# Mamba's sum over states by accumulating transfers into SBUF in place of identity products, with two PSUM banks each for B and C

## The edit

The sum over states moves from PSUM banks 0 and 1 to `YSUM`, 1024 columns of the stream's SBUF tile `key`. VectorE first writes `u * D` there. GpSimd then issues, for each state, a DMA with `accum_op` add of the state's product, 128 partitions of 4 KB (512 KB), from `YC` into `YSUM`; each waits for the one before it of its stream to land. `YC` has two places, half of `big2` and the tile `mt`, so the product by C waits for the transfer of two states before. B's copy moves from `mt` to the tile `xT`. Banks 0 and 1 hold B of even and odd states, banks 2 and 3 hold C of even and odd states, and the broadcasts wait for the reads of two states before. After the last transfer one product with the gate replaces four operations of VectorE. The fixed order of each engine (`RUNS`) is another one; its lists are cut here.

```diff
@@ -108,42 +108,42 @@
 RUNS = {
...
@@ -208,6 +208,9 @@
         MT = [sb(f"mt{s}", [P, NMT]) for s in range(NS)] * ROUNDS
         KEY = [sb(f"key{s}", [P, NKEY]) for s in range(NS)] * ROUNDS
         XN = [KEY[s][:, 0:T].rearrange("p (c n) -> p c n", c=NC) for s in range(NB)]
+        YSUM = [KEY[s][:, T:3 * T].rearrange("p (j n) -> p j n", j=2) for s in range(NB)]
+        YC = [[BIG2[s][:, 2:4, :], MT[s][:, 0:2 * T].rearrange("p (j n) -> p j n", j=2)] for s in range(NB)]
+        BSB = [XT[s][:, PAD:PAD + T] for s in range(NB)]
         PARTS = sb("qkv_parts", [P, 2, 3, T], F32R)
         QSPL = [sb(f"q128_{s}", [96, T]) for s in range(NS)] * ROUNDS
         Q128 = [q[0:N0, :] for q in QSPL]
@@ -289,6 +292,7 @@
         gathered = [[[sem(f"gathered{s}_{h}_{r}") for r in range(2)] for h in range(PAIR)] for s in range(NS)]
         xg_in = [[sem(f"xg_in{s}_{g}") for g in range(NGRP)] for s in range(NS)]
         ys_out = [[sem(f"ys_out{s}_{g}") for g in range(2)] for s in range(NS)]
+        summed = [sem(f"states_summed_stream{s}") for s in range(NS)]
         setup_pool = sem("setup_pool")
         zeroed = sem("scratch_zeroed")
         dve_own = sem("dve_own")
@@ -376,7 +380,6 @@
         m_xd = S("pe", 1)
         m_dt = S("pe", 2)
         m_bc = S("pe", 2 * NM)
-        m_ya = S("pe", 2 * NM)
         m_o = S("pe", 1)
         m_up = S("act", 2)
         m_uz_s = S("act", 4)
@@ -385,7 +388,7 @@
         m_bs = S("act", NM)
         m_da = S("act", 2 * NM)
         m_cv = S("dve", 2)
-        m_mix = S("dve", 5)
+        m_mix = S("dve", 4)
         m_scan = S("dve", 4 * NM)
         m_d1 = S("pool", NM)
 
@@ -632,6 +635,16 @@
                     yield from power(s, l0_var, l0_rs)
                 return layer
 
+            def state_added(s, n):
+                return 16 * (s // NS * NM + n + 1)
+
+            def add_state(s, n):
+                yield
+                pool.wait_ge(m_scan[s], m_scan.at(s, 4 * n + 3))
+                if n:
+                    pool.wait_ge(summed[s % NS], state_added(s, n - 1))
+                pool.dma_start(YSUM[s], YC[s][n % 2], accum_op=ALU.add).then_inc(summed[s % NS], 16)
+
             def mamba(s):
                 yield from ln(n2o, s)
                 yield from ln(n2, s)
@@ -642,7 +655,10 @@
                         pool.wait_ge(m_mix[s], m_mix.at(s, 2))
                     else:
                         pool.wait_ge(m_scan[s], m_scan.at(s, 4 * n - 2))
-                    pool.tensor_tensor(BIG2[s][:, 1, :], BIG1[s][:, 3, :], MT[s][:, 0:T], ALU.mult).then_inc(m_d1[s], 1)
+                    pool.tensor_tensor(BIG2[s][:, 1, :], BIG1[s][:, 3, :], BSB[s], ALU.mult).then_inc(m_d1[s], 1)
+                    if n:
+                        yield from add_state(s, n - 1)
+                yield from add_state(s, NM - 1)
 
             def plain(layer):
 
@@ -842,7 +858,7 @@
                     act.wait_ge(m_bc[s], m_bc.at(s, 2 * n))
                     if n:
                         act.wait_ge(m_d1[s], m_d1.at(s, n - 1))
-                    act.activation(MT[s][:, 0:T], bank(s, 2), ACT.Copy).then_inc(m_bs[s], 1)
+                    act.activation(BSB[s], bank(s, n % 2), ACT.Copy).then_inc(m_bs[s], 1)
                     for j in range(2):
                         yield
                         if n == 0:
@@ -1265,10 +1281,12 @@
                     step(dve.tensor_tensor(BIG1[s][:, j, :], CV[s][:, j, :], UP[s][:, j, PAD:PAD + T], ALU.add))
                     dve.tensor_tensor(BIG1[s][:, 2 + j, :], BIG1[s][:, j, :], BIG1[s][:, 4 + j, :], ALU.mult)\
                         .then_inc(m_mix[s], 1)
+                for j in range(2):
+                    last = dve.tensor_scalar(YSUM[s][:, j, :], BIG1[s][:, 4 + j, :], pr("dm", j), None, ALU.mult)
                 for n in range(NM):
                     yield
                     dve.wait_ge(m_bs[s], m_bs.at(s, n))
-                    dve.tensor_tensor(BIG2[s][:, 0, :], bank(s, 2), BIG1[s][:, 2, :], ALU.mult).then_inc(m_scan[s], 1)
+                    dve.tensor_tensor(BIG2[s][:, 0, :], bank(s, n % 2), BIG1[s][:, 2, :], ALU.mult).then_inc(m_scan[s], 1)
                     yield
                     dve.wait_ge(m_scan[s], m_scan.at(s, 4 * n))
                     for j in range(2):
@@ -1281,17 +1299,14 @@
                     yield
                     dve.wait_ge(m_scan[s], m_scan.at(s, 4 * n + 2))
                     dve.wait_ge(m_bc[s], m_bc.at(s, 2 * n + 1))
-                    if n:
-                        dve.wait_ge(m_ya[s], m_ya.at(s, 2 * n - 1))
-                    dve.tensor_tensor(BIG2[s][:, 2:4, :], UP[s][:, :, PAD:PAD + T],
-                                      bank(s, 3).unsqueeze(1).broadcast_to([P, 2, T]), ALU.mult).then_inc(m_scan[s], 1)
-                yield
-                dve.wait_ge(m_ya[s], m_ya.at(s, 2 * NM - 1))
-                for j in range(2):
-                    step(dve.scalar_tensor_tensor(BIG2[s][:, j, :], BIG1[s][:, 4 + j, :], pr("dm", j), bank(s, j),
-                                                  ALU.mult, ALU.add))
-                    dve.tensor_tensor(BIG2[s][:, j, :], BIG2[s][:, j, :], BIG1[s][:, 6 + j, :], ALU.mult)\
-                        .then_inc(m_mix[s], 1)
+                    if n >= 2:
+                        dve.wait_ge(summed[s % NS], 16 * (s // NS * NM + n - 1))
+                    dve.tensor_tensor(YC[s][n % 2], UP[s][:, :, PAD:PAD + T],
+                                      bank(s, 2 + n % 2).unsqueeze(1).broadcast_to([P, 2, T]), ALU.mult)\
+                        .then_inc(m_scan[s], 1)
+                yield
+                dve.wait_ge(summed[s % NS], 16 * (s // NS + 1) * NM)
+                dve.tensor_tensor(BIG2[s][:, 0:2, :], YSUM[s], BIG1[s][:, 6:8, :], ALU.mult).then_inc(m_mix[s], 1)
                 add_x(s, XN[s][:, :, :])
                 yield
                 dve.wait_ge(m_o[s], m_o.at(s, 0))
@@ -1681,13 +1696,6 @@
                     pe.matmul(bank(s, 2 + j), R8[:, j * P:(j + 1) * P], BT[s][0:8, :],
                               start=True, stop=True).then_inc(m_dt[s], 1)
 
-                def sum_states(n):
-                    yield
-                    pe.wait_ge(m_scan[s], m_scan.at(s, 4 * n + 3))
-                    for j in range(2):
-                        pe.matmul(bank(s, j), ident, BIG2[s][:, 2 + j, :], start=(n == 0), stop=(n == NM - 1))\
-                            .then_inc(m_ya[s], 1)
-
                 for n in range(NM):
                     yield
 
@@ -1696,19 +1704,15 @@
                         pe.wait_ge(m_sp[s], m_sp.at(s, 1))
                     for k in range(2):
                         yield
-                        if n and k == 0:
-                            pe.wait_ge(m_scan[s], m_scan.at(s, 4 * n - 4))
-                            pe.wait_ge(m_bs[s], m_bs.at(s, n - 1))
-                        elif n:
-                            pe.wait_ge(m_scan[s], m_scan.at(s, 4 * n - 1))
+                        if n >= 2:
+                            pe.wait_ge(m_scan[s], m_scan.at(s, 4 * (n - 2) + 3 * k))
+                            if k == 0:
+                                pe.wait_ge(m_bs[s], m_bs.at(s, n - 2))
                         r = 16 * k + n
-                        pe.matmul(bank(s, 2 + k), SM[:, r:r + 1].broadcast_to([96, P]), SPL[s][:, :],
+                        pe.matmul(bank(s, 2 * k + n % 2), SM[:, r:r + 1].broadcast_to([96, P]), SPL[s][:, :],
                                   start=True, stop=True).then_inc(m_bc[s], 1)
-                    if n:
-                        yield from sum_states(n - 1)
-                yield from sum_states(NM - 1)
-                yield
-                pe.wait_ge(m_mix[s], m_mix.at(s, 4))
+                yield
+                pe.wait_ge(m_mix[s], m_mix.at(s, 3))
                 by_token(s, 2, lambda b, c: BIG2[s][:, b, c * P:(c + 1) * P], lambda b: w("m_out", b * P, P), 2)\
                     .then_inc(m_o[s], 1)
```

More of the change, by code:

```diff
@@ L110 @@
     "pe": [
[10 rows of a table removed]
-    "act": [
[8 rows of a table removed]
-    "dve": [
[11 rows of a table removed]
[9 rows of a table added]
+    "act": [
[8 rows of a table added]
+    "dve": [
[11 rows of a table added]
     "pool": [
-        1, 2, 1, 1, 2, 1, 1, 1, 2, 2, 4, 1, 2, 1, 3, 1, 2, 1, 3, 1, 2, 2, 1, 1, 1, 8, 2, 2, 11, 1, 6, 1, 1,
-        2, 5, 1, 2, 1, 3, 1, 3, 1, 3, 1, 1, 28, 18, 17, 1, 1, 2, 1, 1, 2, 1, 1, 18, 19, 16, 16],
[3 rows of a table added]
     "sp": [
-        1, 1, 32, 2, 3, 33, 34, 8, 1, 7, 1, 3, 1, 19],
[1 row of a table added]
 }
```

## The computation

```python
def _mamba_block(x, ln_g, ln_b, W_in, conv_w, conv_b, W_xproj, W_dt, b_dt, A_log, D, W_out):
    ...
    dt, Bm, Cm = jnp.split(x_dbl, [DT_RANK, DT_RANK + D_STATE], axis=-1)
    dt = jax.nn.softplus(jnp.einsum('blr,rd->bld', dt, W_dt) + b_dt)
    A = -jnp.exp(A_log)
    dA = jnp.exp(jnp.einsum('bld,dn->bldn', dt, A))
    dBu = jnp.einsum('bld,bln->bldn', dt * u, Bm)
    def step(hc, inp):
        dA_t, dBu_t, C_t = inp
        hc = dA_t * hc + dBu_t
        y_t = jnp.einsum('bdn,bn->bd', hc, C_t)
        return (hc, y_t)
    ...
    y = jnp.transpose(ys, (1, 0, 2)) + u * D
    y = y * jax.nn.silu(z)
    out = jnp.einsum('bld,dm->blm', y, W_out)
    return x + out
```

## The kernel as it stood

| what | value |
|---|---|
| median of 3 runs | 1420.22 us (1412.8 to 1422.35) |
| the profiled execution | 1427.3 us, span 1425.5 us |
| mean granted TensorE clock | 0.877 |
| PE busy | 1096.7 us, 77% of the span |
| DVE (VectorE) busy | 890.0 us, 62% |
| ACT (ScalarE) busy | 621.4 us, 44% |
| POOL (GpSimd) busy | 280.1 us, 20% |
| identity products of the sum (line 1688), PE | 156.4 us busy, 256 records |
| product by C (line 1286), DVE | 77.4 us busy, 64 of 1213 ns |
| states finished from 240 to 320 us, two samples together | 17 |
| states finished from 500 to 620 us, one sample | 16 |
| Mamba's states | 214 to 740 us, none from 440 to 500 us |

### One profiled run, no edit

One profiled execution on the slowest core, in us unless ns is written; L12 is line 12 of the kernel. 1 busy time (PEld: TensorE's weight loads), 2 busy tenths in 40 slices (PEclk: granted clock), 3 DMA queues, 4 the chain that ended last, 5 costly groups with the idle time before them and its releaser, 6 DMA issues.

```text
span 1425.5 us, 14697 instructions
## 1 busy us (share of the span) xinstructions
PE 1096.7 (77%) x4840; PEld 693.9 (49%) x4840; DVE 890.0 (62%) x1891; ACT 621.4 (44%) x1161; POOL 280.1 (20%) x257
## 2 busy tenths in 40 slices
PE   0988666667768677774886599979989799897881
PEld 0534522224325333441666585445545465787881
DVE  4588679997885788989772255652743751463442
ACT  1532376334543564534873353243262533642330
POOL 0200112333112011317214503100000014013404
PEclk9999876888888678966997899988999989899996
DMA  9000000000000000001554662000000004549882
GB/s 367 12 0 0 1 0 1 0 0 1 0 0 0 1 0 1 0 1 61 154 180 161 217 207 69 8 1 0 1 1 0 1 15 151 180 139 322 272 279 72
DMA packets 46467, 102.52 MB, mean 72 GB/s; under 512 B 4649, under 2 KB 30385, under 8 KB 45745
## 3 DMA queue, kind: packets, MB, share of 16 engines
q1 hardware_dynamic: 41712, 88.25, 18.8%
q0 software_dynamic: 4096, 8.40, 1.9%
q10 hardware_dynamic: 576, 4.87, 0.8%
HBM read 87.21 MB, written 14.29 MB: 71 GB/s over the span
## 4 chain that ended last, share of the span: by engine, by line
PE 43%; DVE 12%; ACT 8%; issue 7%; DMA 7%; POOL 5%; SPq 1%; POOLq 0%; DVEq 0%; ACTq 0%
PE ps L1688 6%; PE ps L1792 5%; PE ps L1854 5%; DMA expert_ring<-in_e_dram 5%; PE ps L1523 3%; PE ps L1824 3%; PE ps L1575 3%; PE ps L1764 3%; POOL slots_dram L664 2%; DVE up L1279 2%; DVE big L1286 2%; PE ps L1812 2%; PE ps L1892 1%; PE ps L1705 1%; PE ps L1866 1%
## 5 line engine op out<-in xcount | busy, mean ns | idle before, releaser
L1792 PE MATMUL ps<-big,expert_ring 128*128 128x128 f32 x1104 | 153.1, 290 | 41.0 <-DMA expert_ring<-in_e_dram 31.1
L1279 DVE TENSOR_TENSOR_SCAN up<-cv,big 128x512 f32<-128x512 f32 x128 | 161.8, 1303 | 15.0 <-ACT cv L852 12.7
L608 POOL TENSOR_TENSOR rstd<-ve,nhalf 128x4 f32<-128x4 f32 (+1 forms) x40 | 44.9, 1124 | 635.1 <-DVE ve L1060 490.2
L1792 PEld LDWEIGHTS ps<-big,expert_ring 128*128 128x128 f32 x1104 | 141.3, 203 | 52.3 <-DMA expert_ring<-in_e_dram 36.5
L1688 PE MATMUL ps<-big,consts 128*128 128x512 f32 x256 | 156.4, 746 | 0.0
L645 POOL TENSOR_TENSOR big<-big,mt 128x512 f32<-128x512 f32 x64 | 87.8, 1373 | 310.6 <-ACT mt L845 189.0
L1854 PE MATMUL ps<-big,weights 128*128 128x512 f32 x256 | 122.2, 624 | 5.2 <-DVE big L1448 5.2
L1705 PE MATMUL ps<-q,row_pick 96*128 96x512 bf16 x128 | 55.4, 450 | 91.0 <-DVE big L1286 68.9
L1764 PE MATMUL ps<-expert_ring,big 128*128 128x128 f32 x736 | 103.2, 286 | 3.8 <-DVE big L1396 1.3
L1396 DVE SCALAR_TENSOR_TENSOR big<-ps,expert_ring,key 128x128 f32<-128x128 f32 x184 | 51.9, 344 | 75.0 <-PE ps L1792 61.6
L1764 PEld LDWEIGHTS ps<-expert_ring,big 128*128 128x128 f32 x736 | 94.6, 201 | 8.3 <-ACT big L898 3.9
(11 more groups left out here) (247 smaller groups left out, 1934.1 us busy)
## 6 DMA issues: line engine op xcount, KB each, us to landing
expert_ring<-in_e_dram SPq DMA_DIRECT2D x46, 836.0 KB, 4.9
expert_ring<-in_e_dram SPq DMA_DIRECT2D x46, 578.0 KB, 4.0
big<-slots_dram SPq DMA_DIRECT2D x20, 256.0 KB, 4.6
results_dram<-mt SPq DMA_DIRECT2D x20, 256.0 KB, 4.9
weights<-in_w_dram ACTq DMA_DIRECT2D x1, 3072.0 KB, 16.8
slots_dram<-big SPq DMA_DIRECT2D x2, 1024.0 KB, 15.3
weights<-in_w_dram SPq DMA_DIRECT2D x1, 1600.0 KB, 13.3
big<-in_sel_dram SPq DMA_DIRECT2D x1, 1024.0 KB, 7.0
```

The costliest lines, as they stand in the source:

```text
L1279: dve.tensor_tensor_scan(UP[s][:, j, PAD:PAD + T], CV[s][:, j, :], BIG2[s][:, j, :], 0.0, ALU.mult, ALU.add).then_inc(m_scan[s], 1)
L1792: last = pe.matmul(bank4(s, r if m else b % 2)[:, k, :], ring[:, q % RING, r * T + k * P:r * T + (k + 1) * P], XGT[s][:, b // 4 % 4, b % 4 ...
```

## Timing with the edit

The kernel needs nearly the same time, 0.49% more.

The changed kernel took 1425.71 us, the median of 29 runs (1419.28 to 1434.2), against 1418.86 us of the kernel before (29 runs, 1411.56 to 1426.68): ratio 1.0049, 95% interval 1.0035 to 1.0064. It is 0.5% slower, where about 1% faster was forecast.

A forecast was written before the change was run, and what follows sets the result against it. The prediction took VectorE to bound paired Mamba samples, with TensorE also on the path where one runs beside another layer. 20 minus 3 minus 8 plus 7 is 16 us off: 1404 us, range 1375 to 1460.

The forecast's parts named there:

- 24 were counted: Gain side of the sum: 20 us of VectorE's idle time plus 7 us elsewhere, minus 3 us for the clock.
- VectorE hides the products while two samples run together: From 240 to 320 us VectorE is busy 75.43 of 80 us; removing TensorE's identity products there gives next to nothing.
- 20 of 35 us of VectorE's idle time: From 320 to 420 and 500 to 620 us VectorE idles 35 us; removing the products wins about 20.
- 7 us elsewhere: Outside those stretches, the removed products no longer delay other work: 7 us gained.
- 6% of the chain, about 85 us: Share of the chain held by the 256 removed product records, 156.4 us of TensorE busy.
- the lower clock costs 3 us: TensorE, less busy, may get a lower clock than 0.80 to 0.88 for its remaining work: 3 us lost.
- an accumulate lands in 4 to 7 us: Each of 64 accumulating 512 KB transfers lands in 4 to 7 us, so 5 to 8 us a state.
- it hides where two samples share VectorE: Two samples together take 9.4 us for each stream's state, so the transfer's 5 to 8 us hides.
- it costs the last sample 8 us: Last sample, alone beside expert loads: transfers cost 0 to 2.4 us times 16 states, taken as 8 us.
- 5.6 us a state: Pace of the last sample's states by the chain, against which the transfer's 5 to 8 us was priced.
- The strongest way to slower: Accumulate takes 9 us with issue: last sample loses 54 us, third 24, less 35 won; 1463 us.

## Looking back

### Why the prediction was wrong

**The outcome.** The accumulating transfers are the main cause of the 0.5% loss: they cost 21 us where the prediction counted 8. The changed kernel took 1425.71 us with them and 1405.06 us with each replaced by a bare semaphore signal. About 15 of the 21 us hang on the bytes of the last sample's transfers: with these alone cut from 512 to 64 KB the kernel took 1410.85 us. On the other side stands a gain of 16 us where 24 were counted (27 for the products, less 3 for the clock). The kernel before with its identity products cut to 8 of 512 columns took 1408.98 us against 1420.98, 12 us less, and everything else in the change without the transfers gives about 4 more (1405.06 us): the order, the double banks, the rest of the products' work and VectorE's shorter end together. So 12 and 4 down and 21 up; these runs and the changed kernel's come from different occasions, which moves the 21 to 23. The split holds for the new order; in the old one the kernel with transfers took 1448.43 us. The stated range, 1375 to 1460 us, holds the time only because it reaches far to both sides of the kernel before; the direction was wrong.

**That VectorE hides the products while two samples run together: right.** It was busy 75.43 of 80 us before and 74.32 after, with 32 us less on TensorE.

**That taking the products out gives back 20 of 35 us of VectorE's idle time, and 7 us elsewhere: a step that failed.** 27 us were counted, 24 less the clock's 3; narrow products alone gave 12 and the whole change without its transfers 16. The 20 us were read from 6% of the chain, about 85 us, and from 35 us in which VectorE was idle beside them; for the 7 us no row was named. But 21 of the 35 us, from 320 to 420 us, did not hang on the products' time: with narrow products VectorE was busy 78.53 of these 100 us against 78.70, and that sample's last product by C started 0.5 us earlier. The new order of the engines' steps is what filled this stretch: 86.30 us busy, against 79.53 with all else of the change but the old order. From 500 to 620 us VectorE was busy 106 of 120 us before and 110 with narrow products, and that sample's states took 4.4 us less. The chain's share of a line tells what ended last, not how close the next wait stands behind it.

**That the lower clock costs 3 us: no run isolates it.** The granted clock fell much further than feared, from 0.82 to 0.63 between 200 and 430 us; the 12 and the 16 us are what is left after it. With idle products of the same number put into the changed kernel the clock returned to 0.87 there, the first layer's product went from 676 to 593 ns, and the kernel took 8 to 10 us more. Whatever the higher clock gives back is thus less than what the idle products cost; how large it is in time stays open.

**That an accumulate lands in 4 to 7 us: right.** 4.6 us. That it hides where two samples share VectorE was nearly right: by the traces the first pair lost 3 us and the third sample nothing.

**That it costs the last sample 8 us: the step that failed by most.** By the traces the transfers cost that stretch 14 us (the lead of the kernel without transfers grows from 6.7 to 20.8 us from the end of the third sample to that of the last), and by the medians 21 us in all where 8 were counted. The prediction took each state's price as landing plus issue against 5.6 us a state, each landing as if it were alone. The traces show two things on top. First, landings beside other loads: of the six transfers issued from 704 us on, beside the experts' and their tokens' loads, five took 5.7 to 9.83 us, and the one of 9.83 us alone accounts for 5 us between the changed kernel and the one with 64 KB transfers. Second, GpSimd: it issues the transfers, 0.88 us each, in turn with the other stream's 16 scatters and its own products, and with all transfers cut to 64 KB the last sample's states still took 107.0 us against 101.7 us without transfers. In the stretch of the scatters (670 to 690 us) states came every 5.4 to 5.7 us with transfers of either size and every 4.5 us without: the 5.6 us of the kernel before was not the pace to price against. That the bytes' part comes from company on the DMA engines is read from this trace, where the DMA share was 0.84 from 698 to 715 us; no run takes the other loads away. The experts' loads themselves did not suffer in the median: they landed in 4.0 us before and 4.9 with the change, but in 5.0 without any transfer.

**The strongest way to slower** was named with the right mechanism, the last sample and GpSimd's waits in order, but as a price of 9 us for every state and 24 us in the third sample. Landings of 4.6 us kept it away; only the last sample showed it.

**The order**, which the prediction did not price, matters. In the order of before, the kernel with transfers took 1448.43 us, 21 to 23 more: VectorE then stands 21.5 us for the last transfers of the samples, against 4.7 us.

### What to carry to other kernels

Before moving work off an engine, cut that work as far as the kernel at hand allows, with all waits left in, time it, and look at how much of it the cut left. Here products of 8 columns gave 12 us, with 58 of their 156 us of busy time left, where the chain (85 us) promised far more. The same run tells whether another engine's idle time hangs on that work at all: if the idle time stays, look at the fixed order first. Price a transfer in the place where it will run, beside the other traffic and in the queue of the engine that issues it; 4.6 us alone were up to 9.8 us beside the experts' loads. Before calling a slower load the victim of a new transfer, look at it with the transfer left out. When a short, certain step becomes a transfer, let other work stand between it and whoever reads its result, at the end of the sum too.

### What the runs showed of the hardware

An accumulate from SBUF into SBUF landed in 2.4 us for 64 KB and in 4.6 us for 512 KB (medians), so 448 KB more take 2.2 us, about 210 GB/s. In the kernel before a plain load of 578 KB landed in 4.0 us. The Trainium skill, "DMA: Bandwidth & Descriptors", section "Anatomy of one DMA — SWDGE (gpsimd) path", gives 2.0 us plus the bytes at 436 GB/s for a transfer issued by GpSimd, which would be an estimate of 3.2 us for 512 KB. The trace agrees on the fixed part (2.1 us, worked out from the two sizes) and shows half of that rate for these accumulates. Whether the adding makes the difference no run shows: none has a plain transfer between the same tiles.

An issue of a 512 KB accumulate held GpSimd for 0.88 us, less than the 1.05 us of a scatter (mean).

The same count of wide products, useful or idle, held the granted clock at 0.82 to 0.87 from 200 to 430 us; in the six runs that had them taken out or cut narrow it was 0.60 to 0.64. These are means over time at 2.4 and at 1.2 GHz: the records of one form, the first layer's product in the changed kernel, took from 592 to 1220 ns. The broadcasts of B and C, the same 128 products, took 450 ns each before and 572 ns after.
